# A cross-attention and quantised feed-forward block on one core: weight rounding moved to ScalarE, the Gramian in 32x32 blocks

**Profile.** How to read it: one execution, slowest core, us unless ns; L and a number is a source line. 1 busy time by engine, 2 the same in 40 slices (tenths; PEclk the granted TensorE clock), 3 DMA queues, 4 the chain that set the end, 5 groups by cost and what they waited for, 6 DMA issues and landing times.

```text
span 195.1 us, 2808 instructions
## 1 busy us (share of the span) xinstructions
PE 168.9 (87%) x1055; PEld 126.5 (65%) x1058; DVE 141.5 (72%) x303; ACT 105.9 (54%) x166; POOL 25.3 (13%) x30
## 2 busy tenths in 40 slices
PE   6799999982199897999979792989999997999991
PEld 4798446972199575799956382744444465888881
DVE  1006697479957767897229699579998779999974
ACT  3254339511002193142364635699989849999930
POOL 5400000200000020000000031000890001332000
PEclk9789999999559999999999998599999999999999
DMA  5999993000000000000000000000000000001215
GB/s 152 252 353 421 401 350 107 0 3 0 0 0 2 0 3 0 0 0 2 3 0 0 0 3 0 0 0 0 0 3 0 0 0 3 0 2 57 108 54 215
DMA packets 6140, 12.17 MB, mean 62 GB/s; under 512 B 560, under 2 KB 4016, under 8 KB 6000
## 3 DMA queue, kind: packets, MB, share of 16 engines
q1 hardware_dynamic: 5840, 11.85, 17.8%
q10 hardware_dynamic: 288, 0.16, 0.3%
HBM read 9.90 MB, written 2.10 MB: 62 GB/s over the span
## 4 chain that ended last, share of the span: by engine, by line
PE 70%; DVE 18%; ACT 5%; DMA 3%; issue 2%; DVEq 0%; SPq 0%
PE ps L1163 12%; PE ps L951 7%; PE ps L1138 7%; PE ps L1133 6%; PE ps L941 6%; PE ps L912 5%; PE ps L1073 4%; PE ps L963 4%; PE ps L974 3%; PE ps L1087 3%; DMA arena<-ctx_in_dram 3%; PE ps L1113 2%; PE ps L1062 2%; PE ps L1082 2%; DVE sm L766 2%
## 5 line engine op out<-in xcount | busy, mean ns | idle before, releaser
L1163 PE MATMUL ps<-woutq,arena 128*128 128x256 f16 x256 | 28.7, 273 | 1.3 <-ACT arena L559 0.7
L1163 PEld LDWEIGHTS ps<-woutq,arena 128*128 128x128 f16 x256 | 24.7, 98 | 5.3 <-ACT arena L559 1.5
L544 ACT ACTIVATE arena<-ps,colv,sm 128x512 f32<-128x512 f32 x32 | 23.7, 781 | 2.0 <-PE ps L1138 0.5
L866 DVE SCALAR_TENSOR_TENSOR arena<-scr,sm,arena 128x1024 f16<-128x1024 int16 x16 | 21.3, 1372 | 0.0
L845 DVE TENSOR_REDUCE sm<-arena 128x1 f32<-128x1024 f32 (+1 forms) x17 | 18.9, 1148 | 2.5 <-ACT arena L544 2.5
L1138 PE MATMUL ps<-arena,winq 128*128 128x512 bf16 x64 | 18.6, 379 | 0.1
L1133 PE MATMUL ps<-arena,winq 128*128 128x512 bf16 x61 | 17.9, 379 | 0.5 <-ACT arena L536 0.5
L559 ACT ACTIVATE arena<-arena,sm 128x1024 f16<-128x1024 f32 x15 | 16.4, 1134 | 0.0
L941 PE MATMUL ps<-wvo,arena 128*128 128x256 f32 x64 | 15.0, 385 | 0.0
L899 PE MATMUL ps<-ones 128*128 128x256 bf16 x90 | 13.8, 312 | 1.0 <-POOL ones L341 1.0
L951 PE MATMUL ps<-arena,wqk 128*128 128x512 f32 x32 | 14.0, 595 | 0.0
(11 more groups left out here) (213 smaller groups left out, 301.2 us busy)
## 6 DMA issues: line engine op xcount, KB each, us to landing
tabs<-tab_dram SPq DMA_DIRECT2D x1, 2416.0 KB, 19.4
arena<-x_dram SPq DMA_DIRECT2D x4, 512.0 KB, 11.1
out_dram<-arena SPq DMA_DIRECT2D x8, 256.0 KB, 2.1
arena<-ctx_in_dram SPq DMA_DIRECT2D x4, 448.0 KB, 7.2
arena<-winT_dram SPq DMA_DIRECT2D x1, 1024.0 KB, 18.7
arena<-wout_dram SPq DMA_DIRECT2D x1, 1024.0 KB, 20.1
arena<-wqT_dram SPq DMA_DIRECT2D x1, 256.0 KB, 9.2
arena<-wkT_dram SPq DMA_DIRECT2D x1, 256.0 KB, 9.2
```

The lines of the kernel that those rows point to most:

```text
L544: a.activation(H[:, f, 512 * c:512 * c + 512], bank("M1", n), ACT.Gelu, bias=colv[:, 6 + f:7 + f], scale=sc1[:, f:f + 1]).then_inc(S["h_re ...
L866: v.scalar_tensor_tensor(out=part, in0=scr16[:, n % 4, :], scalar=rf[:, f:f + 1], in1=piece(Hhi, n), op0=ALU.mult, op1=ALU.subtract).then_ ...
L1163: return t.matmul(o[k // 2][:, 256 * (k % 2):256 * (k % 2) + 256], part[:, t0:t0 + 128], woutq[:, f, :], start=start, stop=stop)
```

**Timings so far.**

| | us |
|---|---|
| median of three runs | 196.56 (196.24 to 198.36) |
| the profiled execution | 196.93 |
| its span in the profile | 195.1 |
| mean granted TensorE clock | 0.948 of 2.4 GHz |

**Computes.**

```
c    = fft(q).real * fft(k).real - i * fft(q).imag * fft(k).imag      # per channel, q = LN(x) Wq + bq, k = ctx Wk + bk
corr = irfft(c), averaged over heads and channels                      # 2048 values
the int(2 ln 2048) = 15 largest of corr, their softmax as weights over 15 delays
x    = x + (sum over delays of weight * roll(v, delay)) Wo + bo        # v = ctx Wv + bv
y    = LN(x), rounded to 16 bits by its largest absolute value
h    = gelu(y W_in + b_in), W_in rounded to 8 bits per column; h rounded to 16 bits
x    = x + h W_out + b_out, W_out rounded to 8 bits per row
```

**Patch.**

- VectorE keeps the two maxima and the scales (W_in's now ahead of its XD copies), ScalarE does all rounding in calls of `quantise`, two blocks of 128x256 at a time: one call before its first Gramian copy, three after its second, two after `bvo`, two after the exponentials. TensorE waits for `woutq_ready` before M2.
- The Gramian's 128x128 matmuls become, for each group and each half of the channels, four matmuls of 32 columns of weights by 32 moving columns, each into its own 32 partitions of the bank. A bank then holds 128 used columns, and one engine copies all of it: ScalarE banks 0 and 2, VectorE 1 and 3.
- WB, with its two copies by ScalarE, goes from before ME to behind the inverse.
- The first context piece is loaded and waited for in two halves; the table IB is loaded from the SP queue behind the q and k weights, no longer from ScalarE's. The filler before CD has 18 matmuls instead of 16, that after TY1 14 instead of 20.

```diff
@@ sync
-            for i in range(4):
+            for h in range(2):
+                sp.dma_start(cx[0:NC, 512 * h:512 * h + 512], c3[:, 512 * h:512 * h + 512]).then_inc(ld_half[h], 16)
+            for i in range(1, 4):
                 sp.dma_start(cx[0:NC, 1024 * i:1024 * i + 1024], c3[:, 1024 * i:1024 * i + 1024]).then_inc(ld_ctx[i], 16)
             for w_s, w in ((wqT_s, wqT), (wkT_s, wkT)):
                 sp.dma_start(w_s, w.rearrange("(h p) n -> p h n", p=128)).then_inc(S["ld_wqk"], 16)
+            sp.dma_start(tb("IB"), tab[:, at["IB"][0]:at["IB"][1]]).then_inc(S["ld_ib"], 16)
@@ scalar
-            act.dma_start(tb("IB"), tab[:, at["IB"][0]:at["IB"][1]]).then_inc(S["ld_ib"], 16)
...
-            for i in range(4):
+            def quantise(w3, scales, to, f):
+                for k in range(2):
+                    ins_ = a.activation(wtmp[:, k], w3[:, f + k, :], ACT.Identity, bias=posM, scale=scales[:, f + k:f + k + 1])
+                link(ins_)
+                for k in range(2):
+                    ins_ = a.activation(to[:, f + k, :], wtmp[:, k], ACT.Identity, bias=negM)
+                link(ins_)
+                return ins_
+
+            act.wait_ge(S["ss1_ready"], 1)
+            quantise(win3, ss1, winq_t, 0)
+            for i in (0, 2):
                 filled(act, "GR", i)
-                for j in (0, 1):
-                    q = slice(32 * j, 32 * j + 32)
-                    ins_ = a.copy(gram[q, 4 * i:4 * i + 4, :],
-                                  bank("GR", i).rearrange("p (g c) -> p g c", g=4)[q, :, q])
-                ins_.then_inc(S["gram_a"], 1)
+                a.copy(gram[:, 4 * i:4 * i + 4, :], bank("GR", i)[:, 0:128].rearrange("p (g c) -> p g c", g=4)).then_inc(S["gram_a"], 1)
+            for f in range(2, 8, 2):
+                quantise(win3, ss1, winq_t, f)
+            a.copy(warm[:, 1:2], one).then_inc(S["wt_ready"], 1)
             filled(act, "WVO", 0)
...
-            for i in range(2):
-                filled(act, "WB", i)
-                a.copy(winq[:, i, :], bank("WB", i).bitcast(bf16)).then_inc(S["winq_ready"], 1)
+            act.wait_ge(S["ss2_ready"], 1)
+            for f in range(0, 4, 2):
+                quantise(wou3, ss2, woutq, f)
             act.wait_ge(S["bt_zero"], 1)
...
             a.activation(ex, mean, ACT.Exp, bias=negmx).then_inc(S["ex_ready"], 1)
+            for f in range(4, 8, 2):
+                quantise(wou3, ss2, woutq, f)
+            a.copy(warm[:, 1:2], one).then_inc(S["woutq_ready"], 1)
...
             deviation(0, 2)
+            for i in range(2):
+                filled(act, "WB", i)
+                a.copy(winq[:, i, :], bank("WB", i).bitcast(bf16)).then_inc(S["winq_ready"], 1)
             normalise(0)
@@ vector
-            for f in range(8):
-                link(v.tensor_scalar(wtmp, win3[:, f, :], ss1[:, f:f + 1], MAGIC, ALU.mult, ALU.add))
-                link(v.tensor_scalar(winq_t[:, f, :], wtmp, MAGIC, None, ALU.subtract))
...
-            for i in range(4):
+            for i in (1, 3):
                 filled(dve, "GR", i)
-                for j in (2, 3):
-                    q = slice(32 * j, 32 * j + 32)
-                    ins_ = v.tensor_copy(gram[q, 4 * i:4 * i + 4, :],
-                                         bank("GR", i).rearrange("p (g c) -> p g c", g=4)[q, :, q])
-                ins_.then_inc(S["gram_d"], 1)
-                for f in range(2 * i, 2 * i + 2):
-                    quantise_out(f)
+                v.tensor_copy(gram[:, 4 * i:4 * i + 4, :], bank("GR", i)[:, 0:128].rearrange("p (g c) -> p g c", g=4)).then_inc(S["gram_d"], 1)
@@ tensor
-            keep_clock(0, 16)
+            keep_clock(0, 18)
...
+                    if i == 0 and k % 2 == 0:
+                        pe.wait_ge(ld_half[k // 2], 16)
...
                 for m in range(4):
-                    g = 4 * i + m
                     for k in range(2):
-                        c0 = 2048 * k + 128 * g
-                        last = t.matmul(o[:, 128 * m:128 * m + 128], qt[:, c0:c0 + 128], xt[:, c0:c0 + 128],
-                                        start=(k == 0), stop=(k == 1))
+                        for j in range(NJ):
+                            q = slice(32 * j, 32 * j + 32)
+                            c0 = 2048 * k + 128 * (4 * i + m) + 32 * j
+                            last = t.matmul(o[q, 32 * m:32 * m + 32], qt[:, c0:c0 + 32], xt[:, c0:c0 + 32],
+                                            start=(k == 0), stop=(k == 1))
...
-                pe.wait_ge(S["gram_a"], i + 1)
-                pe.wait_ge(S["gram_d"], i + 1)
+                pe.wait_ge(S["gram_a" if i % 2 == 0 else "gram_d"], i // 2 + 1)
...
-                    keep_clock(1 + i // 2, (20, 12, 6, 4)[i // 2])
+                    keep_clock(1 + i // 2, (14, 12, 6, 4)[i // 2])
```

More of the change, by code:

```diff
@@ L161, in build @@
         ins = sb("ins", [NS, NM])
-        sm = sb("sm", [128, 704])
+        sm = sb("sm", [128, 705])
         sq = [0]
@@ L167, in small @@
             return sm[0:p, sq[0] - n:sq[0]]
-        eps, one, posM, mhalf, ve = *(small(1) for _ in range(4)), small(4)
+        eps, one, posM, negM, mhalf, ve = *(small(1) for _ in range(5)), small(4)
         wqb = small(2)
@@ L207, in build @@
         ld_ctx = [sem(f"ld_ctx{i}") for i in range(4)]
+        ld_half = [sem(f"ld_half{i}") for i in range(2)]
         ld_xs = [sem(f"ld_x{i}") for i in range(4)]
@@ L213, in build @@
         order += [("QP", i) for i in range(8)] + [("XD", i) for i in range(8)]
-        order += [("GR", i) for i in range(4)] + [("UU", 0), ("WVO", 0), ("IN", 0), ("BVO", 0), ("WB", 0), ("WB", 1)]
+        order += [("GR", i) for i in range(4)] + [("UU", 0), ("WVO", 0), ("IN", 0), ("BVO", 0)]
         order += [("ME", 0), ("TM", 0), ("VP", 0), ("BC", 0), ("VP", 1), ("EQ", 0), ("VP", 2), ("W1", 0), ("W2", 0)]
@@ L220, in build @@
             order += [("IV", i), ("TR", i + 2)]
-        order += [("IV", 6), ("IV", 7)]
+        order += [("IV", 6), ("IV", 7), ("WB", 0), ("WB", 1)]
         for i in range(0, 8, 2):
@@ L345, in _ @@
             g.memset(posM, MAGIC)
+            g.memset(negM, -MAGIC)
             g.memset(eps, 1e-5)
@@ L636, in _ @@
                 projected(i)
+            dve.wait_ge(S["ld_win"], 16)
+            win3 = wraw[:, 0:2048].rearrange("p (f d) -> p f d", f=8)
+            link(v.tensor_reduce(wx, win3, AX.X, ALU.max, apply_absolute_value=True))
+            link(v.tensor_scalar(wx, wx, 1e-8, None, ALU.max))
+            link(v.reciprocal(ss1, wx))
+            v.tensor_scalar(ss1, ss1, 127.0, None, ALU.mult).then_inc(S["ss1_ready"], 1)
             for k in range(1, 8, 2):
@@ L906, in _ @@
                 bq, h = i // 2, i % 2
-                if h == 0:
+                if h == 0 and bq:
                     pe.wait_ge(ld_ctx[bq], 16)
@@ L970, in gramian @@
                 for m in range(4):
[L971 removed]
                     for k in range(2):
[L973 to L979 removed]
+                        for j in range(NJ):
[3 more added lines that the diff above has]
+                                            start=(k == 0), stop=(k == 1))
+                            if c0 == 0:
+                                t.matmul(o[q, 0:32], ct[:, 0:32], dcr[:, 0, :], start=False, stop=False)
+                                t.matmul(o[q, 0:32], ct[:, 2048:2080], dcr[:, 1, :], start=False, stop=False)
+                                t.matmul(o[q, 0:32], tb("IB", 1)[:, 256:288], qrow[:], start=False, stop=False)
                 done(last)
             def second_step(i):
[L983 to L984 removed]
+                pe.wait_ge(S["gram_a" if i % 2 == 0 else "gram_d"], i // 2 + 1)
                 for g in range(4 * i, 4 * i + 4):
@@ L1016, in _ @@
             done(last)
-            pe.wait_ge(S["identb_ready"], 1)
-            for h in range(2):
-                o = take_bank(pe, "WB", h).bitcast(bf16)
-                for f in range(8):
-                    last = t.transpose(o[:, 128 * f:128 * f + 128], winq_t[:, f, 128 * h:128 * h + 128], identb[:])
-                done(last)
             pe.wait_ge(S["own_ready"], 1)
@@ L1105, in _ @@
             inverse(7)
+            pe.wait_ge(S["identb_ready"], 1)
+            pe.wait_ge(S["wt_ready"], 1)
+            for h in range(2):
+                o = take_bank(pe, "WB", h).bitcast(bf16)
+                for f in range(8):
+                    last = t.transpose(o[:, 128 * f:128 * f + 128], winq_t[:, f, 128 * h:128 * h + 128], identb[:])
+                done(last)
             for i in range(8):
```

28 lines of the change are left out of this document (9 added, 19 removed).

**Forecast.** VectorE's maxima and rounding, with TensorE idle and its clock falling, were taken to bound 40.7 to 65.7 us; -1.8 - 10.4 + 2.5 + 1.2 - 1.0 = -9.5 gave 187.1 us, range 183 to 193.

**Outcome.** Faster: a run takes 3.7% less time than it did.

| | before | after |
|---|---|---|
| median of four runs | 196.53 us (196.24 to 198.36) | 190.00 us (189.07 to 192.35) |
| the profiled execution | 196.93 | 190.37 |
| its span | 195.1 | 188.6 |
| mean granted TensorE clock | 0.948 | 0.955 |

The ratio after to before is 0.9634, 95% interval 0.955 to 0.9717: 6.5 us less, where 9.5 less was forecast. The time lies inside the range of 183 to 193 and outside the forecast's own 185 to 189.5; it is that of rival (b). Executions of one program differ in the granted clock: of the changed kernel, run again on another chip (experiment 9), one of six had a mean clock of 0.989 and took 183.45 us and the others 0.944 to 0.972 and 186.73 to 190.03, and no ratio is given where they were spread so widely.

What follows compares the result with a forecast made beforehand.

Steps and rivals of the forecast that it cites:

- rival (b): Clock falls twice, at the front or before TY0 and after X, or ScalarE later: 3.4 us more, 190.5; chance 0.18.
- X: Start of the IN product, behind three VectorE steps; forecast to move from 65.66 to 55.2 us, minus 10.4.
- Front, -1.8: Context transform starts about 1.4 us earlier and ends near 13.5 instead of 15.3 us, if the clock stays up.
- The Gramian, 30 ns per record: Four Gramian units: 256 small records at 30 ns each, 7.7 us; bounds 1.9 and 14.8 us.
- The 0.6 us for changes of arrangement: Gramian to second step: six TensorE switches between blocks and full weights, 0.1 us each taken, 0 to 0.2 possible.
- All at the full clock because TensorE no longer stops: Gramian and second step: 12.2 us from 40.7 to 52.9 us, without a fall of the clock.
- ScalarE late, +2.5: Before the exponentials: ScalarE's rounding makes it ready at X + 11.0 instead of X + 8.5, everything behind 2.5 us later.
- The new hole, +1.2 of 0 to 3.4: TensorE waits 2.5 us for W1 after VP2; one half-clock stretch follows, plus 1.2 us (0 to 3.4).
- WB and TY, -1.0 of at most -1.9: W_in transposes behind the inverse: later filler can keep the clock up, at most -1.9, or cost up to 1; -1.0 taken.
- (a): Kinder rival: short ScalarE steps, no clock lost after X, full clock at 120 us: 184.5 us; chance 0.17.
- (c): Rival in the Gramian: a small matmul steps by 58 ns, 7.2 us more, 194.3 us; chance 0.11.
- (d): Rival in the Gramian units: a column-group record costs a full one, 111 ns or more, 20.7 us: 207.8; chance 0.06.

Runs made afterwards that it cites:

- experiment 9: The changed kernel again, unaltered, on another chip: 188.54 us (183.45 to 190.03), no ratio given.
- experiment 3: experiment 1 with the Gramian of before (128x128 matmuls, banks copied by both engines): 183.94 us, ratio 0.935.
- experiment 7: Kernel before with only the Gramian in 32x32 blocks, one engine per copy, VectorE still rounding: 193.09 us, ratio 0.9843.
- experiment 8: experiment 1 with Gramian units 0 and 1 in blocks, 2 and 3 as 128x128 matmuls: 181.38 us, again 182.51; with the old front 182.91.
- experiment 1: Changed kernel with ScalarE's four calls rounding W_out moved: two behind the exponentials, two behind place(0) and place(1): 184.62 us, ratio 0.9386.
- experiment 4: Changed kernel with each Gramian unit's matmuls issued twice into the same bank: 196.05 us, one execution.
- experiment 2: Changed kernel with 16 unused filler matmuls ahead of the wait for wn, before W1: 186.96 us, ratio 0.9445.
- Experiment 6: experiment 1 with WB and its two ScalarE copies back at the old place before ME: 185.42 us, ratio 0.9418.

**Why the prediction was right or wrong.**

**Direction and main step: right.** VectorE's rounding stood in the chain, and X moved from 25.7 to 16.0 us after XD's last copy. Experiments 3 and 7 show that this is the rounding's doing: without the blocks X comes 13.97 us after the Gramian's start, where it was 24.88 before (40.78 to 65.66), and with the blocks alone X stays 24.19 us behind the last copy.

**Front, -1.8: mis-sized.** The profiles differ by 0.95, and experiment 8 shows nothing. I took the end of CD from the last piece's landing plus its work; TensorE then stopped for piece 1, 1.30 us up to 8.38, which the step did not count, and the landings move by more than a microsecond between executions (first of the other pieces 6.2 us after its issue here, 7.4 in experiment 1, 5.5 in experiment 4).

**The Gramian, 30 ns per record: wrong, and the total near by luck.** The timeline of TensorE's weight loads of the kernel after, beside the earlier trace rows:

```profile
40.28 1.24 PEld L988 LDWEIGHTS ps<-arena 128*32 128x32 f32 x126
...
44.17 0.65 PEld L988 LDWEIGHTS ps<-arena 128*32 128x32 f32 x64
```

That is a step of 10 ns, at the granted clock of 1.00. The step that I took from L979's two loads was too long by nearly three times. The Trainium skill, TensorE: Matmul & The Clock Gate, section Back-to-back issue gap, is further off with 62 ns per matmul (with hardware decode off; no run here shows how that was set), and its floor of about 25 ns is undercut as well. What the step missed is that the supply of instructions is a resource of its own: 15 ns per instruction once it is short (experiment 4), which is 30 ns per record again, though for another reason. The 0.6 us for changes of arrangement is a term that no row had priced, and nothing like it is seen: in the timeline of experiment 4, at 44.2, 44.9 and 45.9 us, blocks and full weights follow each other without idle time.

**"All at the full clock because TensorE no longer stops": wrong.** It stopped twice, 1.53 and 0.81 us, and from 46.2 the half clock doubled the second step (3.55 against 1.8), WVO (3.57 against 1.97) and IN (1.69 against 1.07). The text named just this as a sign of the step: no gap over 0.5 us. The errors nearly cancelled: the second step ended 11.65 us after the Gramian's start (39.83 to 51.48), where 12.2 was forecast. What the sum lacked stands behind it: VectorE's three steps were through at 53.66, and IN waited for WVO until 55.06. So -10.4 was forecast for X and -9.65 measured from XD's last copy. Without both errors the gain was larger, as experiment 8 shows with 12.57 us from the Gramian's start to X, against 15.23. Why the clock falls at 46.2 stays open. It does so before the second hole, which is thus not the cause (experiment 9 shows the same); it came in every profile with four block units, and in none of the four that have two such units or none and VectorE free of the rounding (experiments 3 and 8). Whether the first hole or the small blocks themselves bring it was not told apart.

**ScalarE late, +2.5: the wait right, the size in part by luck.** It measured +2.46, but 0.6 of that is IN at the half clock (1.69 against 1.07), which the step did not hold. ScalarE's lateness is 1.9, and experiment 1 takes all of it away by order alone. The two calls took 4.0 us in the chain (58.22 to 62.26), where 4.45 was forecast: a pair of ACTIVATEs with scale and bias 1.00 to 1.11, a pair with bias alone 0.92.

**The new hole, +1.2 of 0 to 3.4: the mechanism right, the term mis-sized.** It measured +3.40, the upper bound. I had taken a half-clock stretch of 3.4 us with part of it under VectorE's work; it lasted 6.8 us, over most of W2 and of the 24 VP records, all on TensorE's own chain, 0.6 + 2.7 us. In the second profile of the same kernel (experiment 9) the term is only 1.7. Experiments 1 and 2 each bring MX back to 7.6 us behind W1. In the first profile it is 2.2 of the 3.0 us by which the forecast missed; the front has 0.85 and X 0.75 more, WB and TY 0.85 less, and 0.1 is left over. This is rival (b)'s mechanism, a second fall of the clock, at about its price; but the places were before IN and after W1, and (b) had named the front or TY0 for the second.

**WB and TY, -1.0 of at most -1.9: -1.85.** The clock was full there. Experiment 6 gives nearly all of it back in its profile (1.8 us), its median less; and experiment 7, with WB at the old place too, has 42.91 us for this stage, so the old order by itself varies between 42.9 and 43.9.

**Rivals.** (a) fell with the hole. (c) and (d) fell with the 10 ns: a record on a column group costs a tenth of a full one's 117 ns as long as instructions are there.

**What to carry to other kernels.**

When work moves to a free engine, order it there by who waits: here the rounding of W_out, half of it put behind the exponentials instead of ahead of them, was worth 5.3 us by the stages of the profiles, two for the delay and three for the clock that fell behind the hole. Price a hole of TensorE with the clock behind it, over the whole chain that follows. And before cutting matmuls into blocks, count instructions beside columns: 256 small records gained nothing that could be told over 64 full ones, and 128 small with 32 full ones brought X 1.2 to 1.4 us nearer in the profiles.

**What the runs showed of the hardware.**

- f32 records of 128 x 32 weights and 32 moving columns on four column groups stepped by 10 ns (126 loads in 1.24 us) at a granted clock of 1.00, where a full record steps by 117.
- Their supply runs dry, and from then on holes stand 254 to 256 instructions apart: 0.8 to 2.05 us long, 0.16 and 0.23 where TensorE ran at the half clock and needed the instructions more slowly, ended 1.3 to 1.5 us after a 16 KB transfer has landed (experiment 4 and the changed kernel), and 15 ns per instruction sustained.
- The granted clock went to half at 46.2 us in the changed kernel, after TensorE had been busy for 4.81 of 6.34 us since the Gramian's start, with one hole of 1.53; with the Gramian of before it stayed at 1.00 through this stage. Behind the wait for W1 it fell at 70.1, after an idle stretch of 1.89 us and one of 0.78; with the first filled by matmuls it stayed at 1.00.
- The same context loads landed between 5.5 and 7.4 us (the first of three) after their issue from one execution to the next.
- Whether the half clock comes is not decided by TensorE's instructions alone: the same records with a first hole of 1.60 us (experiment 9) and of 1.33 us (experiment 8, same chip) had the clock fall inside the hole in the one and stay at 1.00 in the other.
